# Attention and mixture of experts: ScalarE normalises two of four batches, zeros go ahead of the first weights, and the first expert's rows are loaded by the sync engine and prepared in halves

### What is the reference?

```python
def reference(x, Wqkv_w, Wqkv_b, out_w, out_b, gate_weight, wi, wo):
    xn = _layernorm(x, axis=-1)                        # (4, 512, 256)
    # attention, 16 heads of 16
    qkv = xn @ Wqkv_w.T + Wqkv_b
    attn = softmax(q @ k.T / sqrt(16)); ctx = attn @ v
    attention = ctx @ out_w.T + out_b
    # experts: T = 2048 tokens, E = 8, C = 320
    gate = tokens @ gate_weight.T
    probs = softmax(gate); top1_idx = argmax(gate)
    mask = one_hot(top1_idx, E)
    ranks = cumsum(mask, axis=0) - mask
    mask = mask * (ranks < C)                          # later tokens are dropped
    weight = mask * probs
    dispatch_data = einsum('tec,th->ech', sec_mask_f, tokens)
    h = gelu(einsum('ech,ehi->eci', dispatch_data, wi))          # 256 -> 1024
    expert_out = einsum('eci,eih->ech', h, wo)                   # 1024 -> 256
    ans = einsum('tec,ech->th', combine_weights, expert_out)
    return x + attention + ans
```

### Which lines change?

- ScalarE normalises batches 2 and 3 with one Identity activation per tile (scale is the reciprocal deviation, bias is minus mean times that reciprocal, which VectorE computes in `shifts`). VectorE still normalises batches 0 and 1. The order of value copies, roots and of TensorE's count, rank and value products is moved to suit.
- The sync engine issues the first expert's weight loads only after the zeros have landed; before, it waited for the last batch of tokens only, as the zeros do.
- The rows of expert 0 are loaded by the sync engine, at its ninth store, once all scatters have landed; before, GpSimd loaded them.
- Expert 0's rows are turned, copied and subtracted in two halves (`kt` 0 and 1) with semaphores of their own, and the first products wait for each half. The filler products after the turning are 6 instead of 30.

```diff
--- before.py
+++ after.py
@@ -208,6 +208,7 @@
         t_a = new("t_a", [P, NT, E], F32)
         t_b = new("t_b", [P, NT, E], F32)
         warm = new("warm", [P, 1], F32)
+        shift = new("shift", [P, B, TB], F32)
         dump = new("dump", [P, NT], F32)
         to_slot = new("to_slot", [P, NT], I32)
         from_slot = new("from_slot", [P, NT], I32)
@@ -226,6 +227,7 @@
         d_x = [sem(f"d_x{b}") for b in range(B)]
         d_w, d_small, d_zero = sem("d_w"), sem("d_small"), sem("d_zero")
         s_const, s_pool, s_warm = sem("s_const"), sem("s_pool"), sem("s_warm")
+        s_shift, s_xna = sem("s_shift"), sem("s_xna")
         s_ln, s_var, s_root, s_xn = sem("s_ln"), sem("s_var"), sem("s_root"), sem("s_xn")
         s_wT, s_wTh, s_wTl = sem("s_wT"), sem("s_wTh"), sem("s_wTl")
         s_xT, s_xTh, s_xTl = sem("s_xT"), sem("s_xTh"), sem("s_xTl")
@@ -241,6 +243,7 @@
         w_hi = [sem(f"w_hi{k}") for k in range(4)]
         w_lo = [sem(f"w_lo{k}") for k in range(4)]
         s_yhalf = sem("s_yhalf")
+        s_xdT0, s_xdh0, s_xdl0 = sem("s_xdT0"), sem("s_xdh0"), sem("s_xdl0")
         d_xd, s_xdT, s_xdh, s_xdl = [sem(f"d_xd{n}") for n in range(4)], sem("s_xdT"), sem("s_xdh"), sem("s_xdl")
         s_h, s_gelu, s_gh, s_gl = sem("s_h"), sem("s_gelu"), sem("s_gh"), sem("s_gl")
         s_y, s_yT, s_yb, s_yr, d_y = sem("s_y"), sem("s_yT"), sem("s_yb"), sem("s_yr"), sem("d_y")
@@ -332,8 +335,10 @@
         def load_rows(eng, e):
 
             rows = xd[e % 2]
-            if after(e, 1):
-                eng.wait_ge(s_xdT, e - 1)
+            if e == 2:
+                eng.wait_ge(s_xdT0, KT)
+            elif after(e, 2):
+                eng.wait_ge(s_xdT, e - 2)
             eng.dma_start(rows[:, 0:2, :], xd_d[bass.ds(e * CAP, 2 * P), :].rearrange("(t p) d -> p t d", p=P)
                           ).then_inc(rows_sem(e), 16)
             eng.dma_start(rows[0:CAP - 2 * P, 2, :], xd_d[bass.ds(e * CAP + 2 * P, CAP - 2 * P), :]
@@ -365,13 +370,15 @@
                              ).then_inc(d_y, 16)
                 sp.dma_start(yd_d[bass.ds(e * CAP + 2 * P, CAP - 2 * P), :], y_rows[0:CAP - 2 * P, 2, :]).then_inc(d_y, 16)
 
-            sp.wait_ge(d_x[B - 1], 16)
+            sp.wait_ge(d_zero, 16)
             for k in range(4):
                 load_piece(k, 0)
             for n in range(N_QK):
                 b, m = divmod(n, QK_TILES)
                 sp.wait_ge(s_lo, n + 1)
                 if n == RING:
+                    sp.wait_ge(d_scatter, 16 * NT)
+                    load_rows(sp, 0)
                     sp.wait_ge(rows_sem(0), 32)
                 dst = parts_d[b, m // KT].rearrange("c (m p) s -> p c m s", p=P)[:, :, m % KT, :]
                 sp.dma_start(dst, parts[:, n % RING, :, :].bitcast(F32)).then_inc(d_parts[n % RING], 16)
@@ -470,7 +477,6 @@
                 pool.wait_ge(s_wol, 1)
 
             pool.wait_ge(d_scatter, 16 * NT)
-            load_rows(pool, 0)
             pool.wait_ge(s_qk, N_QK)
             load_rows(pool, 1)
             split_low(2, 0)
@@ -649,6 +655,13 @@
                 act.activation(bvb[:, kt, :], zeros[:, 0:P], ACT.Identity, bias=b_cols[:, QK_TILES + kt:QK_TILES + kt + 1]
                                ).then_inc(s_bvb, 1)
 
+            def normalise_tokens(b):
+                act.wait_ge(s_shift, b - 1)
+                for t in range(TB):
+                    last = act.activation(xn[:, b * TB + t, :], acc[:, b * TB + t, :], ACT.Identity,
+                                          bias=shift[:, b, t:t + 1], scale=rstd[:, b, t:t + 1])
+                last.then_inc(s_xna, 1)
+
             def split_high(k, e):
                 act.wait_ge(d_raw[k], 16 * e + 16)
                 if after(e, 0):
@@ -670,11 +683,15 @@
             values_out(1)
             tokens_high(1)
             root(2)
-            for t in range(2, 2 * TB):
+            values_out(2)
+            values_out(3)
+            normalise_tokens(2)
+            for t in range(TB, 2 * TB):
                 values_out(t)
+            root(3)
             tokens_high(2)
-            root(3)
             parts_high(0)
+            normalise_tokens(3)
             parts_high(1)
             act.wait_ge(s_wT, 6)
             act.activation(woT[:], ps[:, 2, :].rearrange("p (k d) -> p k d", k=KT), ACT.Copy).then_inc(s_wTh, 1)
@@ -689,8 +706,13 @@
             act.activation(warm[:], warm[:], ACT.Gelu)
             act.wait_ge(s_wTh, 6)
 
+            def first_rows_high():
+                for kt in range(KT):
+                    act.wait_ge(s_xdT0, kt + 1)
+                    act.activation(xdT_h[:, kt, :], ps[:, row_bank(0) + kt, 0:CAP], ACT.Copy).then_inc(s_xdh0, 1)
+
             def rows_high(e):
-                act.wait_ge(s_xdT, e + 1)
+                act.wait_ge(s_xdT, e)
                 if after(e, 0):
                     wait_used(act, 1, e - 1)
                 act.activation(xdT_h[:], ps[:, row_bank(e):row_bank(e) + 2, 0:CAP], ACT.Copy).then_inc(s_xdh, 1)
@@ -699,7 +721,7 @@
                 parts_high(n)
                 if n in RAW_AT:
                     split_high(RAW_AT.index(n), 0)
-            rows_high(0)
+            first_rows_high()
 
             def turn_max(g):
 
@@ -819,6 +841,12 @@
                 chain(ln, s_ln, last)
                 dve.tensor_scalar(vare[:, b, :], mv[:, b, :, 1], EPS, None, ALU.add).then_inc(s_var, 1)
 
+            def shifts(b):
+                dve.wait_ge(s_root, b + 1)
+                chain(ln, s_ln, dve.reciprocal(rstd[:, b, :], vare[:, b, :]))
+                dve.scalar_tensor_tensor(out=shift[:, b, :], in0=mv[:, b, :, 0], scalar=-1.0, in1=rstd[:, b, :],
+                                         op0=ALU.mult, op1=ALU.mult).then_inc(s_shift, 1)
+
             def normalise_tokens(b):
                 dve.wait_ge(s_root, b + 1)
                 chain(ln, s_ln, dve.reciprocal(rstd[:, b, :], vare[:, b, :]))
@@ -913,8 +941,14 @@
                 dve.tensor_tensor(piece(k, wi_l, wo_l), piece(k, raw_wi, raw_wo), piece(k, wi_h, wo_h).bitcast(F32),
                                   ALU.subtract).then_inc(w_lo[k], 1)
 
+            def first_rows_low():
+                for kt in range(KT):
+                    dve.wait_ge(s_xdh0, kt + 1)
+                    dve.tensor_tensor(xdT_l[:, kt, :], ps[:, row_bank(0) + kt, 0:CAP], xdT_h[:, kt, :].bitcast(F32), ALU.subtract
+                                      ).then_inc(s_xdl0, 1)
+
             def rows_low(e):
-                dve.wait_ge(s_xdh, e + 1)
+                dve.wait_ge(s_xdh, e)
                 dve.tensor_tensor(xdT_l[:], ps[:, row_bank(e):row_bank(e) + 2, 0:CAP], xdT_h[:].bitcast(F32), ALU.subtract
                                   ).then_inc(s_xdl, 1)
 
@@ -926,15 +960,15 @@
                                          ).then_inc(s_lo, 1)
 
             statistics(2)
+            shifts(2)
             tokens_low(1)
-            normalise_tokens(2)
             weights_low(2)
             weights_low(3)
             statistics(3)
             choose_experts(0)
+            shifts(3)
             tokens_low(2)
             tile_counts(0)
-            normalise_tokens(3)
             slots(0)
             tokens_low(3)
             for n in range(QK_FIRST):
@@ -946,7 +980,7 @@
                 parts_low(n)
                 if n in LOW_AT:
                     split_low(LOW_AT.index(n), 0)
-            rows_low(0)
+            first_rows_low()
             dve.wait_ge(s_bvp, 1)
             dve.wait_ge(d_small, 16 * LOADS_SMALL)
             dve.tensor_tensor(bias[:], ps[:, 7, 0:D], bias[:], ALU.add).then_inc(s_bias, 1)
@@ -1072,7 +1106,10 @@
 
 
             def turn_tokens(b):
-                pe.wait_ge(s_xn, b + 1)
+                if b < 2:
+                    pe.wait_ge(s_xn, b + 1)
+                else:
+                    pe.wait_ge(s_xna, b - 1)
                 if b >= 2:
                     pe.wait_ge(s_xTl, 2 * b - 3)
                 for kt in range(KT):
@@ -1158,13 +1195,13 @@
             values(1, range(TB))
             turn_tokens(2)
             queries_keys(0)
+            count(0)
             queries_keys(1)
-            count(0)
             turn_output_weights()
-            values(2, range(2))
             rank(0)
+            values(2, range(1))
             turn_tokens(3)
-            values(2, range(2, TB))
+            values(2, range(1, TB))
             queries_keys(2)
             values(3, range(TB))
 
@@ -1176,6 +1213,13 @@
                 for kt in range(KT):
                     last = pe.matmul(ps[:, 7, 0:D], bvb[:, kt, :], woT[:, kt, :], start=kt == 0, stop=kt == KT - 1)
                 last.then_inc(s_bvp, 1)
+
+            def turn_first_rows():
+                pe.wait_ge(rows_sem(0), 32)
+                for kt in range(KT):
+                    for r, (at, rows) in enumerate(ROW_TILES):
+                        last = turn(ps[:, row_bank(0) + kt, at:at + rows], xd[0][0:rows, r, kt * P:(kt + 1) * P], ident[0:rows, 0:rows])
```

(13 more changed lines are left out.)

### Where does the old version spend its time?

How to read it: one execution, slowest core, us unless ns; L and a number is a source line. 1 busy time by engine, 2 the same in 40 slices (tenths; PEclk the granted TensorE clock), 3 DMA queues, 4 the chain that set the end, 5 groups by cost and what they waited for, 6 DMA issues and landing times.

```text
span 398.0 us, 6911 instructions
## 1 busy us (share of the span) xinstructions
PE 373.5 (94%) x2647; PEld 249.4 (63%) x2647; DVE 274.3 (69%) x364; ACT 258.7 (65%) x350; POOL 187.8 (47%) x261
## 2 busy tenths in 40 slices
PE   7899989999999999999989999999999999998882
PEld 6888869989898989899833334444434444343331
DVE  4986563384856666574578888898888888885112
ACT  1666736475565738374477787787787777788760
POOL 2106771198223352324074656647766477563120
PEclk9999999999999999999999999999999999999998
DMA  6696959969736665340071330616325171200101
GB/s 227 209 369 228 332 199 326 394 199 279 233 90 223 195 217 173 107 139 15 21 201 55 100 61 12 154 56 133 83 68 106 44 161 55 56 1 3 54 2 53
DMA packets 35948, 56.03 MB, mean 141 GB/s; under 512 B 4351, under 2 KB 22797, under 8 KB 35917
## 3 DMA queue, kind: packets, MB, share of 16 engines
q1 hardware_dynamic: 27344, 34.22, 26.2%
q0 software_dynamic: 7344, 20.20, 19.2%
q10 hardware_dynamic: 1228, 1.19, 0.9%
HBM read 37.37 MB, written 17.83 MB: 139 GB/s over the span
## 4 chain that ended last, share of the span: by engine, by line
PE 57%; DVE 12%; issue 9%; POOL 8%; DMA 8%; ACT 3%; ACTq 0%; SPq 0%; DVEq 0%; POOLq 0%
PE ps L1337 14%; PE ps L1215 10%; PE ps L1069 8%; PE ps L1321 7%; PE ps L1071 7%; PE ps L1070 6%; DVE negm L961 6%; PE ps L1064 6%; DMA slots_scratch<-zeros 4%; POOL slots_scratch L461 4%; DVE wi_l L913 2%; POOL wo_l L451 2%; ACT probs L771 2%; DMA b_rows<-in_L_attn_Wqkv_b 2%; DVE hidden L987 1%
## 5 line engine op out<-in xcount | busy, mean ns | idle before, releaser
L961 DVE TENSOR_REDUCE negm<-ps 128x2 f32<-128x1024 f32 x128 | 153.3, 1222 | 35.7 <-PE ps L1215 35.0
L771 ACT ACTIVATE probs<-ps 128x1024 f32<-128x1024 f32 x128 | 127.0, 1024 | 40.7 <-PE ps L1321 39.5
L451 POOL TENSOR_TENSOR wo_l<-raw_wo,wo_h 128x1024 fp32r<-128x1024 f32 x16 | 38.9, 2435 | 76.1 <-ACT wo_h L656 76.1
L1337 PE MATMUL ps<-probs,vslot 128*32 128x512 f32 (+1 forms) x640 | 71.4, 519 | 2.7 <-ACT poT L752 2.5
L1215 PE MATMUL ps<-stack 48*128 48x512 f32 x256 | 60.0, 465 | 2.9 <-DVE negm L961 1.3
L987 DVE TENSOR_TENSOR hidden<-g,hidden 128x640 fp32r<-128x640 f32 x32 | 32.8, 1027 | 39.9 <-ACT hidden L722 39.9
L1321 PE MATMUL ps<-stack 50*128 50x512 f32 x256 | 54.1, 441 | 3.3 <-DVE negm L961 3.3
L489 POOL DMA_DIRECT2D stack<-parts_scratch x96 | 48.9, 523 | 1.5 <-PE ps L1071 1.3
L1215 PEld LDWEIGHTS ps<-stack 48*128 48x128 f32 x256 | 24.0, 184 | 36.1 <-DVE negm L961 15.0
L1321 PEld LDWEIGHTS ps<-stack 50*128 50x128 f32 x256 | 23.7, 184 | 30.4 <-DVE negm L961 12.6
L1069 PE MATMUL ps<-hidden,wo_h 128*128 128x320 f32 x128 | 41.6, 325 | 0.6 <-POOL wo_l L451 0.6
(11 more groups left out here) (156 smaller groups left out, 638.9 us busy)
## 6 DMA issues: line engine op xcount, KB each, us to landing
stack<-parts_scratch POOLq DMA_DIRECT2D x96, 128.0 KB, 3.5
raw_wi<-in_L_ffn_wi SPq DMA_DIRECT2D x16, 512.0 KB, 5.4
raw_wo<-in_L_ffn_wo SPq DMA_DIRECT2D x16, 512.0 KB, 4.7
parts_scratch<-parts SPq DMA_DIRECT2D x16, 512.0 KB, 5.0
slots_scratch<-zeros POOLq DMA_DIRECT2D x1, 2560.0 KB, 16.5
acc<-in_L_attn_hidden_states SPq DMA_DIRECT2D x4, 512.0 KB, 5.1
expert_rows_scratch<-y_rows SPq DMA_DIRECT2D x8, 256.0 KB, 2.1
out<-acc SPq DMA_DIRECT2D x3, 512.0 KB, 2.9
```

The source lines that it names most:

```text
L451: pool.tensor_tensor(piece(k, wi_l, wo_l), piece(k, raw_wi, raw_wo), piece(k, wi_h, wo_h).bitcast(F32), ALU.subtract).then_inc(w_lo[k], 1)
L771: act.activation(probs[:, st, HP * pr:HP * pr + HP, :], ps[:, 2 * slot:2 * slot + 2, :], ACT.Exp, scale=SCALE).then_inc(s_exp, 1)
L961: dve.tensor_reduce(negm[:, g % 2, c:HG * TB:8], ps[:, slot:slot + 2, :], AX_X, ALU.max, negate=True).then_inc(s_red, 1)
L1337: last = pe.matmul(ps[32 * j:32 * j + 32, 6, col], vslot[:, u, st, j, :], probs[:, st, j, col], start=(st == 0), stop=(st == TB - 1 and ha ...
```

### How fast was the old version?

| what | value |
|---|---|
| time, median of 3 runs (lowest to highest) | 400.26 us (400.09 to 402.38) |
| the profiled execution's own time | 399.79 us |
| its span in the trace | 398.0 us |
| mean granted TensorE clock | 0.996 of full speed |
| busy share of the span: TensorE, VectorE, ScalarE, GpSimd | 94%, 69%, 65%, 47% |
| busy us of 20 to 30 us: TensorE, VectorE, ScalarE | 10.00, 8.80, 6.14 |
| busy us of 50 to 60 us: TensorE, VectorE, ScalarE | 8.36, 6.07, 3.73 |
| TensorE's waits from 12 to 62 us | 1.6 for the rows of expert 0, 0.9 for xT_l |
| weights' and zeros' DMA issues | zeros at 15.17 us, weights from 14.55 us |

### Faster or slower?

New time over old: 0.9957, so close to no change.

| | before | changed |
|---|---|---|
| time, median of 17 runs each | 401.05 us | 399.3 us |
| ratio, 95% interval | | 0.9957 (0.9941 to 0.9974) |
| the profiled execution's own time, span | 399.79, 398.0 us | 399.3, 397.1 us |
| mean granted TensorE clock | 0.996 | 0.996 |

The change made the kernel faster by 0.43%, about 1.7 us where 2.9 us had been forecast. The table's 401.05 us is the kernel before, run again beside the changed one. One of the changed kernel's 17 executions (404.14 us, granted clock 0.982) was in the slow state and is left out of the ratio.

The account below looks back on a forecast made before the run. TensorE was taken as the bound ahead of the experts; the rows' wait gone, fewer fillers and halved preparation would start expert 0 2.9 us earlier, carried whole to the end: 400.3 - 2.9 = 397.4 us, range 396.2 to 399.3.

Parts of the forecast that it names:

- The gain at expert 0: At expert 0's first product: it would start near 57.3 instead of 60.21 us, 2.9 us earlier.
- Everything behind (stores, next weights, rows) moves with it: After expert 0's start: stores, next weights and rows would move along, so the 2.9 us would arrive whole at the end.
- lack of waits: TensorE has almost no waits up to 54.1 us and would hardly wait later, so the 2.9 us should arrive whole.
- The scatters' landing: Ahead of expert 0: with zeros landing near 25 us, the scatters would land near 51, not 53.6 us.
- The rows' wait: Ahead of expert 0: rows loaded by about 54.5 us, before the fillers end at 55.6, removing the 1.6 us wait.
- TensorE's list: TensorE's own work up to the end of queries and keys at 54.1 us would not shrink.
- The feared loss of 4 us: Ahead of 54.1 us: ScalarE, given some 3 us of normalising, falls behind; TensorE waits some 4 us; time 401.4 us.
- The halves: Before expert 0: half the turning 0.6 us, then half copy, half subtraction and handoffs about 1.1 instead of 1.75 us.

### Why was the prediction wrong in its size?

The forecast was 397.4 us, 2.9 us less than before; measured were 399.3 us beside 401.05 us for the kernel before, 1.7 us less (ratio 0.9957, 0.9941 to 0.9974). The direction was right, the size was not. Of the 1.9 us between 397.4 and 399.3 us, 0.8 are the kernel before itself, which took 400.26 us in three runs and 401.05 us in seventeen; the other 1.1 us are the gain. Where a time is given beside the first value product, it is counted from TensorE's first value product in the same trace: the changed kernel's execution reached it 0.9 us later (14.86 against 13.98 us), though nothing ahead of it was changed.

**Main cause.** The gain at expert 0 was taken for the gain at the end ("Everything behind (stores, next weights, rows) moves with it"). That is the main step that failed. The stores and weights do not follow expert 0's start but the landing of its rows. How soon expert 1 gets on is set by the weights of its second layer, which are queued among eight stores of 512 KB; these transfers start only when expert 0's rows have landed. In the two traces the stores began at 57.29 us before and at 57.38 us after, and ScalarE's copy of those weights, which stands ahead of work that TensorE needs, came at 76.63 and 76.88 us. Beside the first value product, expert 0 started 1.9 us earlier (44.33 against 46.23 us), the copy only 0.6 us (62.02 against 62.65 us) and expert 2 0.65 us (78.05 against 78.70 us). Two runs show it from both sides. With the stores of the changed kernel not waiting for the rows' landing, expert 0 started at the same place and the copy 1.2 us earlier, and the ratio fell from 0.9957 to 0.9923 (0.990 to 0.9946); from the first value product to the end that trace is 1.1 us shorter than the changed kernel's. With only the halved preparation put into the kernel before, expert 0 started 1.3 us earlier, 1.6 us were then lost in one wait for yT, and the ratio was 0.9997 (0.9969 to 1.0025). The sign had been in the trace of before: ScalarE waited 5.03 us for that weight piece, and TensorE took up ScalarE's next result (expert 0's output, yT) at 78.34 us, 0.05 us after it was ready. It was just in time. Its lack of waits was read as proof that it would run ahead.

**The gain at expert 0.** This step failed too: 2.9 us were forecast, and measured were 1.0 us on the clock of the two traces (59.19 against 60.21 us), or 1.9 us beside the first value product. The terms of it follow.

**The scatters' landing.** The forecast had zeros sent first bring the last landing from 53.6 to about 51 us. Zeros did land in 10.2 instead of 16.5 us, and the scatters did start with the first index (30.32 instead of 31.91 us), held again at the ninth by the second index. That index had been taken to stay at 39.25 us; it came at 40.66 us, 0.9 us of it the later start of that execution and 0.5 us its own later place, so the last scatter was issued at 50.02 us. And it took 4.4 us from issue to landing instead of 2.49 us and landed at 54.4 us, about 39.6 us after the first value product in both kernels. The eighth store took 7.0 us in both and landed 0.6 us after the last scatter's issue before, but 3.1 us after it in the changed kernel. With two of the stores that run beside the scatters held back in the changed kernel (one execution), the last landings took 2.4 to 2.5 us: the scatters wait behind the stores in the DMA engines. The Trainium skill, on its page "DMA: Bandwidth & Descriptors", section "Issuing engines are not separate DMA queues", says that DMAs started by the scalar, sync and GpSimd engines run on the same 16 DMA engines and interleave; these runs agree, with 4.4 against 2.4 us for one scatter issued by GpSimd beside stores issued by the sync engine. With zeros first as the only change the ratio was 0.9993 (0.997 to 1.0016).

**The rows' wait.** The wait for expert 0's rows was to vanish, with their load done by about 54.5 us. The rows were turned at 57.40 us and 0.38 of the 1.64 us of waiting stayed, for the reason above. What moved the landing of the rows beside the first value product, by about 0.7 us, was chiefly the load's issue by the sync engine: 3.0 us from scatter landing to turning instead of 3.6. With only that load moved to the sync engine, the ratio was 0.9979 (0.9961 to 0.9998).

**TensorE's list.** It was taken as unchanged. It became 0.5 us longer (40.4 instead of 39.9 us from the first value product to the last query and key product), because VectorE's shifts wait for a square root ahead of the low part of batch 1, and TensorE's wait for that part grew from 0.9 to 1.3 us; with VectorE normalising again it was 39.95 us. Four tiles take ScalarE 2.07 us, against VectorE's 1.38, so the two batches took it 4.1 us where about 3 had been forecast. The Trainium skill, page "ScalarE: Activation LUTs", section "What ACT_TABLE_LOAD costs", puts an activation with immediates at 186 ns and 0.833 ns an element, with some 93 ns for each per-partition operand and 93 ns of overlap; an estimate from that page is 0.49 us for 256 elements with two such operands, and this trace has 0.52 us a tile. A further 0.9 us of the later list end in the profiled execution is that execution's later start, not the change. The feared loss of 4 us did not come.

**The halves.** From the turning's start to the first product the forecast had about 1.7 us in place of 2.96; measured were 1.79 us. This term was right. By itself (the halved preparation in the kernel before) it gave nothing at the end that could be measured, by the ratio of 0.9997 above.

**What stays open.** The parts do not add up exactly: halves, zeros and the sync engine's load alone give 0.03%, 0.07% and 0.21%, 0.31% together, against 0.43% for the whole, within the intervals. Counted from the first value product, the two traces (both at a granted clock of 0.996) differ by 1.9 us at expert 0, 0.65 us at expert 2, 0.94 us at expert 7 and 1.75 us at the end. So 1.1 us came back behind expert 2, of which the forecast had said nothing and no run shows the cause. The 1.7 us between the medians may also hold a share of the clock. The granted clock differs between executions of one kernel: of 46 executions of the kernel before, measured in two sets beside the single parts, 17 had a mean of 0.994 or more and 16 one of 0.989 or less, with a median of 402.4 us; of the changed kernel's 17, ten and one. The ten have a median of 399.3 us, against 400.1 and 400.9 us for those of the kernel before in its two sets, so at like clock the gain would be 0.9 to 1.6 us. Whether the change makes such falls rarer was not tested. What ScalarE's normalising is worth at the end wasn't settled either.

### What carries over to other kernels?

An engine without waits may be just in time and not the bound. Before carrying a gain from one stage to the end, look for the next transfers that this stage needs, find what releases their issue, and ask whether the change moves that release too; here it was a wait of the sync engine that no data needed, and dropping it was worth 1.4 us more by the medians, 1.1 us by the traces. An engine that takes up a result within 0.1 us of its being ready, as here, may be such a case even if no wait is shown. A transfer's time from issue to landing holds only for the traffic around it: when a change moves a transfer into busier neighbours, price it by a row measured among such neighbours. When two traces are compared to the microsecond, count from a point that the change can't have moved, and look for stretches of half clock in each: one of 3.4 us cost 1.4 us here, as much as the effect that was sought.

### What did the runs show of the hardware?

The same 92 filler products at the start, from 2.60 us on, took 6.59 us in the trace of before and 7.87 us after, and 6.66 to 7.31 us in the six others. Read in stretches of 2 us, with the filler products of each (x) and, in the third number from the right, the granted clock, the kernel before comes first and the changed one second:

```profile
2.60:4.60 2.00, 2.00 (x20) 2.00 (x21) 1.00 0.99 308
4.60:6.60 2.00, 2.00 (x32) 2.00 (x31) 1.00 1.07 371
6.60:8.60 2.00, 2.00 (x40) 2.00 (x38) 1.00 1.08 379
```

```profile
2.60:4.60 2.00, 2.00 (x20) 2.00 (x20) 1.00 1.00 316
4.60:6.60 2.00, 2.00 (x21) 2.00 (x20) 1.00 1.04 368
6.60:8.60 2.00, 2.00 (x27) 2.00 (x25) 1.00 1.06 370
```

The products run at two rates, 106.7 ns from start to start and then 55.8 ns; for 128 columns that is near the clock's two levels, 1.2 and 2.4 GHz. The step from the slower to the faster comes after 26 products before and after 51 in the changed kernel, though TensorE had done the same from 2.60 us on. The granted clock reads 1.00 on both sides of it, but the trace's records of that clock begin only at the step, at 5.33 and at 8.01 us, so the 1.00 ahead of it is no measurement. All eight traces show this, with the step between 5.3 and 8.0 us; no run shows what places it. It moves all that follows by up to 1.3 us.

A fall of the granted clock to half for 3.4 us cost 1.4 us in each of two executions. One scatter of 128 rows took 2.4 us from issue to landing with few transfers beside it and 4.4 us as the last one beside stores; earlier ones beside stores took up to 7.0 us.
